# Three superblocks per graph layer, setup transfers in two groups of partitions, and features centred but not scaled

### What is the reference?

```python
src, dst = (edge_index[0], edge_index[1])
deg = jax.ops.segment_sum(jnp.ones((E,), node_emb.dtype), dst, num_segments=N)
dis = jnp.where(deg > 0, jax.lax.rsqrt(jnp.maximum(deg, 1.0)), 0.0)
norm = dis[src] * dis[dst]
alpha = 1.0 / (L + 1)
x = node_emb
out = x * alpha
for _ in range(L):
    x = jax.ops.segment_sum(x[src] * norm[:, None], dst, num_segments=N)
    out = out + x * alpha
cf = cate_features.T                                  # (E, 5), values below 1250
ce = cate_table[cf] * (cf != 0)[..., None].astype(node_emb.dtype)
cate_emb = layer_norm(ce.reshape(E, CATE * D) @ Wc + bc, ln1_g, ln1_b)
cx = cont_features.T                                  # (E, 8)
mu = cx.mean(0)
var = ((cx - mu) ** 2).mean(0)
cxn = (cx - mu) * jax.lax.rsqrt(var + EPS) * bn_g + bn_b
cont_emb = layer_norm(cxn @ Wq + bq, ln2_g, ln2_b)
seq = jnp.concatenate([cate_emb, cont_emb], axis=1)
seq = layer_norm(jax.nn.relu(seq) @ Wm + bm, ln3_g, ln3_b)
h = jnp.concatenate([out[src], out[dst], seq], axis=1)
return (h @ Wf + bf).reshape(-1)
```

### Which lines change?

Each layer now has three superblocks: the second works 24 of its 48 tiles, all 48 gathers are asked for in the first, and the third also closes the pass and scales the nodes. Ten category gathers fall away with this (14 before, 4 after, in and just ahead of the layers). Many setup transfers of 125 partitions become one of 112 and one of 13, and some move from SyncE's queue to ScalarE's. The features are only centred; their scale goes into the small weights `wqx` and their offset into the bias. The three parts are stored in halves, and parts two and three are cast on ScalarE.

```diff
+HEADS = ((0, 112), (112, P))
+HC = CONT // 2
...
-    plan += [(1, [dict(active=True)]), (1, [dict(cats=(0, 1))])]
+    plan += [(1, [dict(active=True)])]
     for n in range(1, LAYERS + 1):
-        for r, cats in enumerate((((2,) if n == 1 else ()), (), (0,))):
-            plan += [(1, [dict(cats=cats, graph=(n, r), **(dict(close=n) if r == RS2 - 1 else {}))])]
-        plan += [(1, [dict(cats=(1, 2), nodes=n)])]
-        if n < LAYERS:
-            plan += [(1, [dict(cats=(0,))])]
+        plan += [(1, [dict(cats=(0, 1) if n == 1 else (0,), graph=(n, 0))]), (1, [dict(graph=(n, 1))])]
+        plan += [(1, [dict(graph=(n, 2), nodes=n, close=n)])]
...
+def distances(graph):
+    return not graph or graph[0] == 0 or graph[1] != 1
...
-            if p.get("graph") and p["graph"][0]:
+            if not distances(p.get("graph")):
...
-ACT_LEAD = 8
+ACTIVE_TILES = ([(t, 34 + 2 * t) for t in range(TOP)],
+                [(TOP + t, 2 + 2 * t) for t in range(3 * TOP)],
+                [(4 * TOP + t, 3 * t // 2) for t in range(TOP)] + [(5 * TOP + t, 14 + 3 * t // 2) for t in range(TOP)])
+AT_CLOSE = 26
+AT_NODE_STEPS = 34
+AT_NEXT_PASS = 47
+ACT_LEAD = 6
+VECTOR_LEAD = 2
...
-            sp.dma_start(cate_i, cate).then_inc(s_cate, 16)
-            sp.dma_start(cont_f, cont.rearrange("s (c k) -> s c k", c=CONT)).then_inc(s_cont, 16)
+            for a, b in HEADS:
+                sp.dma_start(cont_f[a:b, :, :], cont[a:b, :].rearrange("s (c k) -> s c k", c=CONT)).then_inc(s_cont, 16)
...
-            sp.dma_start(cate16_d, cate_h).then_inc(s_store, 16)
-            sp.wait_ge(s_t16, 1)
-            for k, c in enumerate(CATS):
-                sp.dma_start(T16_d[k].rearrange("(j p) k -> p j k", p=P), T16[:, :, c, :]).then_inc(s_t16st, 16)
+            for a, b in HEADS:
+                sp.dma_start(cate16_d[a:b, :], cate_h[a:b, :]).then_inc(s_store, 16)
...
+            def store_part(k, h):
+                sp.wait_ge(s_cxp[k], h + 1)
+                for a, b in HEADS:
+                    sp.dma_start(cxp_d[k][a:b, h * HC * SB:(h + 1) * HC * SB].rearrange("s (c k) -> s c k", c=HC),
+                                 cont_part[a:b, h * HC:(h + 1) * HC, :]).then_inc(s_pst[h], 16)
+            sp.wait_ge(s_store, 32)
             load_cate(0, 0)
+            sp.wait_ge(s_t16, 1)
+            for k, c in enumerate(CATS):
+                for a, b in HEADS:
+                    sp.dma_start(T16_d[k].rearrange("(j p) k -> p j k", p=P)[a:b, :, :], T16[a:b, :, c, :]).then_inc(s_t16st, 16)
             for k in range(3):
-                sp.wait_ge(s_cxp, k + 1)
-                sp.dma_start(cxp_d[k].rearrange("s (c k) -> s c k", c=CONT), cont_part).then_inc(s_store, 16)
...
+                for h in range(2):
+                    store_part(k, h)
...
-            sp.wait_ge(s_prep, 1)
-            sp.wait_ge(s_store, 64)
+            for h in range(2):
+                sp.wait_ge(s_pst[h], 96)
...
+            def graph_gathers(n):
+                for t in range(SLOTS2):
+                    gather(gath2[:, t, :], u_d[n - 1], packed[:, 0, t:t + 1], s_act_gath[t // TOP])
...
+                if graph and graph[0] and graph[1] == 0:
+                    graph_gathers(graph[0])
...
-                    rows_of(i + 2)
                     pool.wait_ge(s_act, 1)
+                if close:
+                    more_rounds(close)
...
+                    if close and v == AT_CLOSE:
+                        end_pass(close)
...
-                    if nodes is not None and nodes < LAYERS and v == AT_PASS_START:
+                    if nodes is not None and nodes < LAYERS and v == (AT_NEXT_PASS if nodes else AT_PASS_START):
...
-            act.dma_start(ends[:, 0, :], src_e).then_inc(s_ends, 16)
-            act.dma_start(ends[:, 1, :], dst_e).then_inc(s_ends, 16)
+            for a, b in HEADS:
+                act.dma_start(cate_i[a:b, :], cate[a:b, :]).then_inc(s_cate, 16)
+            for k, x in enumerate((src_e, dst_e)):
+                for a, b in HEADS:
+                    act.dma_start(ends[a:b, k, :], x[a:b, :]).then_inc(s_ends, 16)
...
+            for f in range(CONT):
+                if f:
+                    act.wait_ge(s_sqs, f)
+                A(sqj[:, :], cont_f[:, f, :], ACT.Copy, accum_out=bstat[:, 0, f:f + 1]).then_inc(s_sqs, 1)
+            act.wait_ge(s_bmean, 1)
+            for f in range(CONT):
+                act.wait_ge(s_sqs, CONT + f)
+                A(sqj[:, :], cont_f[:, f, :], ACT.Square, bias=bstat[:, 2, f:f + 1], accum_out=bstat[:, 1, f:f + 1]).then_inc(s_sqs, 1)
+            act.wait_ge(s_bv, 1)
+            A(rq[:, 1:2], rq[:, 0:1], ACT.Sqrt).then_inc(s_bv, 1)
+            nc.scalar.preload_act_table_set("natural_log_exp_and_others")
             for k in range(2):
-                for f in range(CONT):
-                    if k:
-                        act.wait_ge(s_bsq, f + 1)
-                    if k or f:
-                        act.wait_ge(s_sqs, k * CONT + f)
-                    A(sqj[:, :], cont_f[:, f, :], (ACT.Copy, ACT.Square)[k], accum_out=bstat[:, k, f:f + 1]).then_inc(s_sqs, 1)
-            act.wait_ge(s_bv, 1)
-            A(bstat[:, 3, :], bstat[:, 2, :], ACT.Sqrt).then_inc(s_bv, 1)
-            nc.scalar.preload_act_table_set("natural_log_exp_and_others")
+                for h in range(2):
+                    act.wait_ge(s_res[k], h + 1)
+                    act.wait_ge(s_pst[h], 32 * (k + 1))
+                    A(cont_part[:, h * HC:(h + 1) * HC, :], cont_f[:, h * HC:(h + 1) * HC, :], ACT.Copy).then_inc(s_cxp[k + 1], 1)
...
-            for c in range(CONT):
-                V.tensor_scalar(cont_f[:, c, :], cont_f[:, c, :], bstat[:, 0, c:c + 1], None, ALU.subtract).then_inc(s_bsq, 1)
...
+            dve.wait_ge(s_cateh, 1)
+            for h in range(2):
+                for f in range(h * HC, (h + 1) * HC):
+                    ins = V.tensor_scalar(cont_part[:, f, :], cont_f[:, f, :], bstat[:, 0, f:f + 1], None, ALU.subtract)
+                link(ins)
+                dve.sem_inc(s_cxp[0], 1)
+            for h in range(2):
+                for f in range(h * HC, (h + 1) * HC):
+                    dve.wait_ge(s_sqs, CONT + f + 1)
+                    ins = V.scalar_tensor_tensor(cont_f[:, f, :], cont_f[:, f, :], bstat[:, 0, f:f + 1], cont_part[:, f, :],
+                                                 ALU.subtract, ALU.subtract)
+                link(ins)
+                dve.sem_inc(s_res[0], 1)
+            link(V.tensor_copy(bst6[:, :, :], bstat[:, 1, :].rearrange("p (o c) -> p o c", o=1).broadcast_to([P, len(XPARTS), CONT])))
+            dve.sem_inc(s_bs, 1)
...
+            for h in range(2):
+                dve.wait_ge(s_cxp[1], h + 1)
+                rest = cont_f[:, h * HC:(h + 1) * HC, :]
+                link(V.tensor_tensor(rest, rest, cont_part[:, h * HC:(h + 1) * HC, :], ALU.subtract))
+                dve.sem_inc(s_res[1], 1)
+            dve.wait_ge(s_bv, 2)
+            link(V.reciprocal(rq[:, 1:2], rq[:, 1:2]))
+            link(V.tensor_scalar(wqs[:, :], wq6[:, :], rq[:, 1:2], bng6[:, 0:1], ALU.mult, ALU.mult))
...
-                ins = V.tensor_scalar(cont_f[:, c, :], cont_f[:, c, :], bnp[:, 0, c:c + 1], bnp[:, 1, c:c + 1], ALU.mult, ALU.add)
-            link(ins)
-            link(V.tensor_copy(cont_part, cont_f))
...
+                        for t, at in ACTIVE_TILES[graph[1]]:
+                            if max(at - VECTOR_LEAD, 0) == v:
+                                active_tile(graph[0], t)
...
+                    first_step = AT_NODE_STEPS if nodes else 5
+                    if v >= first_step and v - first_step < len(steps):
+                        steps[v - first_step]()
```

More of the change, by code:

```diff
@@ L288, in rec_kernel @@
         nround2 = sb("nround2", [P, 2], i32)
-        bnp = sb("bnp", [P, 2, CONT])
+        bst6 = sb("bst6", [P, len(XPARTS), CONT])
+        bng6 = sb("bng6", [XROWS, 1])
+        bnb1 = sb("bnb1", [CONT, 1])
+        rq = sb("rq", [XROWS, 2])
+        wqs = sb("wqs", [XROWS, D])
         onesm = sb("onesm", [P, P])
@@ L342, in rec_kernel @@
         s_keyfill = sem("keys_filled")
-        s_cateh, s_cxp, s_store = sem("cate16_ready"), sem("features_part_ready"), sem("scratch_stored")
-        s_bs, s_bt, s_bsq, s_sqs, s_bv = sem("bn_sums"), sem("bn_totals"), sem("bn_centred"), sem("bn_squares"), sem("bn_sqrt")
+        s_cateh, s_store = sem("cate16_ready"), sem("cate16_stored")
+        s_cxp, s_res = [sem(f"features_part_ready{k}") for k in range(3)], [sem(f"features_rest_ready{k}") for k in range(2)]
+        s_pst = [sem(f"features_part_stored{h}") for h in range(2)]
+        s_bs, s_bt, s_bmean, s_sqs, s_bv = sem("bn_sums"), sem("bn_totals"), sem("bn_means"), sem("bn_squares"), sem("bn_sqrt")
         s_wc, s_tps, s_tev = sem("wc_ready"), sem("T_product"), sem("T_copied")
@@ L445, in node_step @@
             return m % 2, m // 2
-        def distances(graph):
-            return not graph or graph[0] == 0
```

(150 more changed lines are left out.)

78 lines of the change are left out of this document (37 added, 41 removed).

### What does the profiler show before the change?

One profiled execution on the slowest core, in us unless ns is written; L12 is line 12 of the kernel. 1 busy time (PEld: TensorE's weight loads), 2 busy tenths in 40 slices (PEclk: granted clock), 3 DMA queues, 4 the chain that ended last, 5 costly groups with the idle time before them and its releaser, 6 DMA issues.

```text
span 3682.1 us, 66259 instructions
## 1 busy us (share of the span) xinstructions
PE 3313.3 (90%) x16014; PEld 1660.6 (45%) x16014; DVE 3147.1 (85%) x7109; ACT 2541.1 (69%) x5447; POOL 2800.8 (76%) x2092
## 2 busy tenths in 40 slices
PE   1288888997999999999999999999999999999990
PEld 0145544443445454444444444444444444444440
DVE  3788899897878788999999999999999999999970
ACT  2134447775767677777877778778777787787770
POOL 1167888777878675888888888888888888888886
PEclk9988999998999999999999999999999999999995
DMA  3334432222222222222222222222222222222211
GB/s 113 106 100 107 109 96 67 48 59 48 52 65 51 61 42 65 52 59 48 56 57 48 59 53 51 59 49 55 58 47 58 54 51 59 50 55 59 47 30 12
DMA packets 117368, 222.42 MB, mean 60 GB/s; under 512 B 83800, under 2 KB 89864, under 8 KB 100865
## 3 DMA queue, kind: packets, MB, share of 16 engines
q1 hardware_dynamic: 46980, 200.59, 16.2%
q0 software_dynamic: 69680, 19.34, 8.3%
q10 hardware_dynamic: 580, 1.00, 0.1%
HBM read 205.56 MB, written 13.04 MB: 59 GB/s over the span
## 4 chain that ended last, share of the span: by engine, by line
POOL 61%; issue 16%; PE 14%; DVE 4%; DMA 3%; another core or an unknown queue 2%; ACT 0%; POOLq 0%; ACTq 0%; SPq 0%; DVEq 0%
POOL gs L564 35%; PE bank L858 7%; POOL sqj L564 6%; POOL gdst L564 6%; POOL yd_d L671 5%; POOL wide L564 4%; PE bank L787 3%; POOL keys L564 2%; DMA cxp_d<-wide 1%; POOL nodemem L564 1%; PE bank L838 1%; PE bank L802 1%; PE bank L832 1%; DVE wide L1542 1%
## 5 line engine op out<-in xcount | busy, mean ns | idle before, releaser
L858 PE MATMUL bank<-wide,T 125*128 125x500 f16 x11620 | 2668.4, 377 | 85.9 <-DVE wide L1542 76.2
L1542 DVE TENSOR_SCALAR wide<-wide 125x1000 f16<-125x1000 f16 x5270 | 2284.2, 476 | 196.4 <-PE bank L858 185.5
L858 PEld LDWEIGHTS bank<-wide,T 125*128 125x128 f16 x11620 | 1112.3, 99 | 1466.9 <-issue 171.2
L564 POOL DMA_INDIRECT gs<-out_d,slot_src x946 | 1306.3, 1381 | 282.9 <-issue 273.8
L1001 ACT ACTIVATE wide<-dist,one 125x1000 f16<-125x1000 f16 x540 | 606.8, 1124 | 65.4 <-PE bank L858 39.7
L992 ACT ACTIVATE dist<-wide 125x1000 f16<-125x1000 f16 x540 | 553.8, 1026 | 68.0 <-DVE wide L1486 65.3
L564 POOL DMA_INDIRECT wide<-T_d,slot_cate x272 | 364.7, 1341 | 180.0 <-issue 158.9
L938 ACT ACTIVATE wide<-bank,sc_i 64x500 f32<-64x500 f32 x250 | 165.3, 669 | 333.0 <-PE bank L858 333.0
L957 ACT ACTIVATE wide<-wide,b,g 128x500 f32<-128x500 f32 x250 | 200.6, 803 | 175.6 <-DVE wide L1499 171.3
L564 POOL DMA_INDIRECT sqj<-dis_d,listmem x160 | 238.2, 1489 | 67.0 <-issue 64.5
L838 PEld LDWEIGHTS bank<-wm,wide 128*125 128x125 f32 x2000 | 266.0, 196 | 36.7 <-ACT wide L957 3.6
(11 more groups left out here) (224 smaller groups left out, 2282.3 us busy)
## 6 DMA issues: line engine op xcount, KB each, us to landing
wide<-cate_d SPq DMA_DIRECT2D x125, 1220.7 KB
nodemem<-in_node SPq DMA_DIRECT2D x50, 312.5 KB
gs<-out_d,slot_src POOLq DMA_INDIRECT x946
wide<-cxp_d SPq DMA_DIRECT2D x750, 15.6 KB
cxp_d<-wide SPq DMA_DIRECT2D x3, 1953.1 KB
wide<-T_d,slot_cate POOLq DMA_INDIRECT x272
wide<-in_cont SPq DMA_DIRECT2D x1, 3906.2 KB
u_d<-nodemem POOLq DMA_DIRECT2D x3, 976.6 KB, 6.1
```

The source lines that it names most:

```text
L564: G.indirect_dma_start(out=out, out_offset=None, in_=table, in_offset=bass.IndirectOffsetOnAxis(index, 0)).then_inc(done, 16)
L858: ins = mm(psA[q][b][:, 0:BLK], lhsT=T16[:, j, c, :], rhs=onehot[kt % RING][:, b * BLK:(b + 1) * BLK], start=kt == 0, stop=kt == count - 1 ...
L1542: made = V.tensor_scalar(onehot[kt % RING], cate_b[q][:, c, :], float(P * jj), None, ALU.is_equal)
```

### How fast was the old version?

| | before |
|---|---|
| time, median of 3 (lowest to highest) | 3698.2 us (3695.14 to 3700.54) |
| the profiled execution's own time | 3683.9 us |
| its span | 3682.1 us |
| TensorE products busy | 3313.3 us (90%) |
| VectorE busy | 3147.1 us (85%) |
| GpSimd busy | 2800.8 us (76%) |
| ScalarE busy | 2541.1 us (69%) |
| mean DMA rate | 60 GB/s |

### Did it help?

Change in run time: -2.7%.

The changed kernel takes 3593.7 us (median of four runs, 3586.3 to 3607.0) beside 3696.7 us before (3686.3 to 3700.5): a ratio of 0.973, with a 95% interval of 0.969 to 0.977. That is about 100 us less; the forecast was 3574, in a range of 3535 to 3605.

What follows compares the result with a forecast made beforehand. GpSimd was taken to set the end, until TensorE becomes the limit. From 3698.2 us, 84 (end) and 72 (setup) off and 34 (category gathers) on gave 3576, rounded down to 3574; range 3535 to 3605.

Steps and rivals of the forecast that it cites:

- The end of the kernel: After TensorE's last product: GpSimd's gathers stop setting the time, TensorE ends last with a 10 us tail; 84 us off.
- The setup: Before the layers: second superblock's categories land near 113 us instead of 185.4, moving both engines; 72 us off.
- the 75: In the setup: VectorE's remaining work, about 75 us, sets the pace once transfers are split and passes dropped.
- VectorE waiting while each part is stored: In the setup before the change: each part's store takes 16.5 us with VectorE waiting.
- The category gathers: In the layers: ten fewer gathers return 200 wide products to TensorE and drop 80 small transposes; 34 us on.
- no change in TensorE's idle time: In the layers: TensorE's idle time (160.3 busy of 168 us) stays, fewer waits but new ones at 48 gathers.
- strongest way to be slower: Layers wait about 50 us each for gathers, TensorE at lower clock, setup gains nothing; 3798 us; chance of slower 0.03.
- The layers' length: In the layers: five superblocks shrink to three, from about 168 us each layer to some 112.
- The sum: Whole kernel: 3698.2 - 84 - 72 + 34 = 3576 us, rounded down to 3574 for transfers GpSimd no longer issues.
- the layers' cost: In the layers: more wide products on TensorE cost 41 us, less about 7 for dropped transposes; 34 us.

### Why was the prediction right about the end, and too large about the setup?

The main cause: before the change GpSimd's output gathers, with their last copy, ended 79 us after TensorE's last product (3666.9 against 3587.9 us), and the final additions waited for them. With three superblocks a layer and a shorter setup the gathers end 122 us sooner, at 3545.1, and TensorE, whose own end stays where it was (3591.8), sets the time. With 88 of the 946 gathers left out of the kernel before, and nothing else changed, the time fell to 0.979 of before, against 0.973 with the change.

- **The end of the kernel.** The prediction took 84 us off because TensorE would become last with a tail of 10 us. This was right: the stretch behind TensorE's last product went from 94.2 to 13.1 us, which is 81.
- **Both parts are needed.** With the new layers alone, GpSimd stops being last but TensorE is held by more products, and the time falls by about 39 us. With the new setup alone, GpSimd stays last, 92 us behind TensorE, and the time falls by about 29 us. Together they bring about 100: the setup then moves the engine that is last, TensorE, and makes up for the products.
- **The setup: the term that was mis-sized.** The prediction took 72 us off for it: the second superblock's categories would land near 113 us instead of 185.4, with about 75 us of VectorE's remaining work setting the pace. The second superblock started at 136.0 us, which is 49.5 us sooner than before. VectorE did set the pace: it was busy for 46.7 of the 51.0 us from its first work on the statistics (62.6) to the first superblock (113.6), and for all of the 22.4 us from there to the second. It no longer waited for the second superblock's categories, whose load was issued at 115.6. That chain took 73.4 us, near the 75 (what the 75 count is not said). What the prediction had wrong is when the chain can begin: 113 less 75 puts its start at 38 us, and it began at 62.6. ScalarE began the statistics only at 52.6, because the issue of one load of category slots had held its queue for 44.8 us; with that load moved to another queue they began at 43.8, when the features had landed, and the first superblock started 8.8 us sooner. The prediction names no time at which the features land. The two stretches of VectorE's chain in the changed kernel, as windows (stretch and length; busy us and instructions of TensorE, its weight loads, VectorE, ScalarE and GpSimd; clock, DMA share, GB/s):

```profile
62.59:113.57 50.98, 0.37 (x3) 0.29 (x3) 46.69 (x70) 26.58 (x23) 1.23 (x1) 1.00 0.46 137
113.57:135.98 22.41, 17.96 (x72) 7.15 (x73) 22.38 (x62) 10.92 (x12) 17.69 (x13) 1.00 0.45 112
```

- **What in the setup pays.** The prediction gave the split of transfers and the shorter chain of VectorE as one term. By the traces, 9.1 of the 49.5 us come from statistics that begin sooner (52.6 against 61.7 us), 31.5 from a shorter way from there to the first superblock (61.0 against 92.4), and 8.9 from the second superblock, which no longer waits for its categories. The prediction has VectorE waiting while each part is stored, for 16.5 us; before the change it waited 8.1 us for the first store and 4.2 for the second, and worked the rest. The lines of the kernel before for this (start us, us, engine, line, what; idle before and the releaser in brackets):

```profile
61.70 1.04 ACT L920 ACTIVATE sqj<-wide 125x1000 f32<-125x1000 f32 x1 [56.26 <-DMA wide<-in_cont]
...
125.51 4.33 DVE L1201 CAST wide<-wide 125x8000 bf16<-125x8000 f32 x1 [8.05 <-DMA cxp_d<-wide]
...
146.52 4.33 DVE L1220 CAST wide<-wide 125x8000 bf16<-125x8000 f32 x1 [4.15 <-DMA cxp_d<-wide]
...
154.13 1.52 DVE L1486 TENSOR_SCALAR wide<-wide,pidx 125x5000 f16<-125x5000 f16 x1
...
185.45 1.96 DVE L1486 TENSOR_SCALAR wide<-wide,pidx 125x5000 f16<-125x5000 f16 x1 [8.88 <-DMA wide<-cate_d]
```

- With the transfers whole again, and all else of the change kept, the first superblock starts at 156.3 us (154.1 before the change) and the kernel takes 3639.5 us beside 3600.5. Most of the later start comes with ScalarE's queue: the statistics begin at 91.5 us there instead of 52.6, behind issues that hold the queue until 90.2, and the way from them to the first superblock is 64.8 us, still 27.6 shorter than before the change. With whole transfers and features that land as before the change, the first superblock would start near 61.7 + 64.8 = 126.5 us; that is an estimate from these two kernels, and it was not run. The DMA engines' share in the first 50 us is 0.34 with transfers of 125 partitions and 1.03 with 112 and 13. The Trainium skill, page "DMA: Bandwidth & Descriptors", section "Why a DMA increments its semaphore by 16 and not by 1", states that a transfer is spread over the largest number of engines, at most 16, that divides its slowest dimension on both sides. By that page 125 partitions get 5 engines and 112 get 16; 5 of 16 is 0.31 as an estimate from the page, and the 0.34 of this case's trace agrees.
- **The category gathers.** The prediction took 34 us for 200 more wide products and 80 fewer transposes, and no change in TensorE's idle time. From the active list to the plain stretch TensorE's path grew by 43.4 us, 39.4 of it busy and 3.8 idle in the superblocks compared. The idle time changed its kind, as the waits of TensorE in the layers show (line, what it waited for, us in total, times, longest). Those of the changed kernel:

```profile
PE bank L806 <- ACT oh_lo L1017: 17.4, 15, 2.6
PE bank L877 <- DVE wide L1591: 9.0, 14, 1.0
```

and those of the kernel before:

```profile
PE bank L858 <- DVE wide L1542: 9.6, 7, 2.1
...
PE bank L787 <- ACT oh_lo L981: 3.4, 1, 3.4
```

- TensorE waits 17.4 us rather than 3.4 for ScalarE's scaled one-hots of the graph tiles. The prediction's strongest way to be slower was tighter layers that wait some 50 us each for their gathers, at a lower clock. That did not come: ScalarE waited 6.4 us for the gathers in all three layers (3.6 before), and the granted clock in the superblocks compared was 0.98 in both kernels.
- **The layers' length.** The prediction said 112 us a layer. The second takes 131.9 us (superblocks 28 to 31, 1001.0 to 1132.9), against about 168 before. GpSimd had 46.7 us to spare at the end, so this cost nothing there.
- **The sum.** Terms of the profiled pair: 81 and 49.5 off, 43 on, and 10 on in the degree stage, which no term foresaw; that is 77 us, the difference of the two spans, where the forecast's terms make 122. The medians differ by 103, and 3593.7 us lies inside the forecast range, 20 us above the 3574 forecast. The setup was taken 22.5 us too large and the layers' cost 9 us too small; that the median misses by no more than 20 us is in part luck, since executions of this one kernel differ by as much (3586.3 to 3607.0).

### What carries over to other kernels?

When two engines work side by side to the end, find which one ends last and by how much, since that lead is the most that moving work off it can bring; here work was moved onto TensorE, and the time still fell, because GpSimd was 79 us behind it. Look at the number of partitions of every large transfer: a share of the DMA engines near a third, in a stretch that waits for loads, can be time to be had by cutting the transfer so that its rows divide well (here the features landed at 43.8 us instead of 61.7, once the issuing queue was free as well). After a load is moved to another engine's queue, look at how long that queue's issue takes, because the engine's own work waits behind it.

### What was not expected of the hardware?

Issuing can hold an engine far longer than its transfers look: two issues of a small load (375 KB in all, in short pieces) held ScalarE's queue for 44.8 us while the DMA engines were full. With the transfers of 125 partitions left whole, four issues of 0.2 KB each behind that load held it for 83.3 us, though the DMA engines were only a third busy meanwhile (0.33). What an issue waits for was not tried.

Three times the share of the DMA engines brought one and a half times the rate: 1.03 against 0.34, and 194 against 131 GB/s. Why the rate follows the share so little was not tried.

The degree stage, which no kernel here changes, took from 632 to 660 us (superblock 2 to 24) in the eight profiled executions compared. The windows of three following degree superblocks in the repeated run of the changed kernel show one thing that moves it:

```profile
196.65:228.59 31.94, 25.99 (x141) 15.98 (x140) 27.01 (x76) 14.53 (x35) 25.84 (x21) 0.88 0.43 109
228.59:272.21 43.62, 39.68 (x172) 23.42 (x172) 29.34 (x81) 16.09 (x36) 24.99 (x20) 0.69 0.32 83
272.21:304.96 32.75, 27.83 (x153) 17.25 (x153) 26.82 (x76) 14.46 (x35) 26.50 (x21) 0.90 0.44 112
```

The middle one lasts some 11 us longer, at a mean granted clock of 0.69: part of it ran at the lower level, 1.2 GHz. Its products took 231 ns each on average (39.68 us for 172), against 184 and 182 in its neighbours, which is some 8 us; it also holds more products than they do. In this stage TensorE stands idle for several microseconds of each superblock. One of the eight executions has no superblock so long among superblocks 2 to 12, and it has the shortest stage, 632 us. Five have one of about 40 us, and their stage takes 640 to 646 us. The two of the changed kernel have two each, of 40.6 to 43.6 us, and take 657 and 660 us. Whether the change brings the second one about, or chance, two executions cannot show. The 28 us between the shortest and the longest degree stage are more than the 26 us by which the profiled pair falls short of the medians' difference, so comparisons of a few microseconds between these kernels are left open.
